# Block stage of a four-layer network: the -1 and +1 on the exponentials of k and q, on GpSimd instead of VectorE

**Profiler page.** One profiled execution on the slowest core, in us unless ns is written; L12 is line 12 of the kernel. 1 busy time (PEld: TensorE's weight loads), 2 busy tenths in 40 slices (PEclk: granted clock), 3 DMA queues, 4 the chain that ended last, 5 costly groups with the idle time before them and its releaser, 6 DMA issues. The chain is left out here.

```text
span 9994.8 us, 146761 instructions
## 1 busy us (share of the span) xinstructions
PE 8446.2 (85%) x27550; PEld 4583.5 (46%) x27550; DVE 7766.9 (78%) x50195; ACT 5840.0 (58%) x36431; POOL 0.2 (0%) x4
## 2 busy tenths in 40 slices
PE   6879588825888888888888888888888888888887
PEld 5763445413444444444444444444444444444442
DVE  4543333367888888888888888888888888888884
ACT  2113155414667666667666667666666666666661
POOL 0000000000000000000000000000000000000000
PEclk8779688858999999999999999999999999999998
DMA  0000000000000000000000000000000000000000
GB/s 26 0 17 0 8 8 10 6 0 23 26 18 18 18 18 18 26 18 18 18 18 18 26 18 18 18 18 18 26 18 18 18 18 23 21 18 18 18 10 11
DMA packets 22070, 165.23 MB, mean 17 GB/s; under 512 B 5742, under 2 KB 10134, under 8 KB 12246
## 3 DMA queue, kind: packets, MB, share of 16 engines
q1 hardware_dynamic: 17803, 152.03, 3.9%
q10 hardware_dynamic: 3403, 4.59, 0.1%
HBM read 154.50 MB, written 2.11 MB: 16 GB/s over the span
## 5 line engine op out<-in xcount | busy, mean ns | idle before, releaser
L1867 PE MATMUL scan_carr<-top_constants 128*128 128x512 f32 x12288 | 5779.5, 606 | 0.0
L1867 PEld LDWEIGHTS scan_carr<-top_constants 128*128 128x128 f32 x12288 | 2179.1, 191 | 1959.6 <-issue 1959.6
L1863 PE MATMUL scan_carr<-scan_hist,top_constants 128*128 128x32 f32 x4096 | 836.8, 287 | 794.1 <-DVE scan_hist L2007 794.1
L1860 PEld LDWEIGHTS scan_carr<-top_constants 128*128 128x128 f32 x4096 | 778.4, 190 | 1048.7 <-issue 1048.7
L1863 PEld LDWEIGHTS scan_carr<-scan_hist,top_constants 128*128 128x128 f32 x4096 | 609.2, 188 | 1021.2 <-DVE scan_hist L2007 1021.2
L1908 ACT ACTIVATE scan_in_act<-scan_to_act 128x16 f32<-128x16 f32 x2048 | 344.1, 168 | 992.9 <-DVE scan_to_act L1976 992.9
L2007 DVE SCALAR_TENSOR_TENSOR scan_hist<-scan_rec,scan_ug 128x32 f32<-128x32 f32 x2048 | 393.5, 192 | 451.6 <-ACT scan_rec L1920 367.5
L1895 ACT ACTIVATE scan_to_dve<-scan_to_act 128x16 f32<-128x16 f32 x2048 | 344.1, 168 | 680.4 <-DVE scan_to_act L1961 680.4
L1860 PE MATMUL scan_carr<-top_constants 128*128 128x32 f32 x4096 | 623.6, 234 | 69.3 <-PEq L54 69.3
L1961 DVE TENSOR_TENSOR_SCAN scan_to_act<-scan_power 128x48 f32<-128x48 f32 x2048 | 546.1, 267 | 103.5
L1974 DVE TENSOR_TENSOR scan_pairs<-scan_to_dve,scan_units 128x32 f32<-128x32 f32 x4096 | 579.1, 183 | 0.0
(11 more groups left out here) (624 smaller groups left out, 13995.3 us busy)
## 6 DMA issues: line engine op xcount, KB each, us to landing
scan_rows<-recurrence_rows SPq DMA_DIRECT2D x64, 2048.0 KB, 7.0
l_packed<-in_L_attn SPq DMA_DIRECT2D x8, 774.5 KB, 4.2
top_constants<-in_constants SPq DMA_DIRECT2D x1, 2239.0 KB, 10.9
l0f_w<-in_L_ffn_W SPq DMA_DIRECT2D x1, 2048.0 KB
l0f_w<-in_L_ffn_W ACTq DMA_DIRECT2D x1, 2048.0 KB
mod_w<-in_L_wmod SPq DMA_DIRECT2D x4, 384.0 KB, 4.8
l0a_w_in<-in_L_attn_W_in SPq DMA_DIRECT2D x1, 1160.0 KB, 5.5
top_x<-in_x ACTq DMA_DIRECT2D x1, 1024.0 KB, 10.2
```

The source lines that it names most:

```text
L1860: nc.tensor.matmul(carr[s % 2][:, 0:32], c.mean, c.eps32, start=True, stop=False)
L1863: nc.tensor.matmul(carr[s % 2][:, 0:32], c.mean, hist[b][:, r].rearrange("p c n -> p (c n)"), start=False, stop=True).then_inc(carrier, 1)
L1867: nc.tensor.matmul(carr[(s + 1) % 2][:], c.mean, c.square, start=True, stop=True)
```

**Old kernel.**

| | before |
|---|---|
| time, median of 3 runs | 10004.74 us (10004.04 to 10012.23) |
| profiled execution, its own time | 9996.79 us |
| its span in the profile | 9994.8 us |
| PE (TensorE matmul) busy | 8446.2 us (85%) |
| DVE (VectorE) busy | 7766.9 us (78%) |
| ACT (ScalarE) busy | 5840.0 us (58%) |
| POOL (GpSimd) busy | 0.2 us, 4 instructions |
| stretch 1249 to 1966 us, which holds the block stage: DVE, ACT, PE, POOL busy | 265.74, 372.21, 630.87, 0.00 us |

**Task.**

```python
def _block(x, p):
    residual = x
    q = jnp.einsum('nld,da->nla', x, Wq) + bq
    k = jnp.einsum('nld,da->nla', x, Wk) + bk
    v = jnp.einsum('nld,da->nla', x, Wv) + bv
    Q = jax.nn.elu(q) + 1.0
    K = jax.nn.elu(k) + 1.0
    KV = jnp.einsum('nsh,nsh->nh', K, v)
    Ksum = jnp.sum(K, axis=1)
    Z = 1.0 / (Q * Ksum[:, None, :] + EPS_Z)
    V = Q * KV[:, None, :] * Z
    attn = jax.nn.gelu(jnp.einsum('nla,ad->nld', V, Wo) + bo)
    x = _layernorm(attn + residual, ln1_s, ln1_b)
    residual = x
    h = jax.nn.gelu(jnp.einsum('nld,df->nlf', x, Wf1) + bf1)
    ff = jax.nn.gelu(jnp.einsum('nlf,fd->nld', h, Wf2) + bf2)
    x = _layernorm(ff + residual, ln2_s, ln2_b)
    return (x, None)
out, _ = jax.lax.scan(_block, x, params)
```

**Change tried.** The two additions on the exponentials, 32 of k and 32 of q over the eight blocks, are issued on GpSimd, with the same operands, the same waits and the same signals. VectorE keeps its waits on `k_one` and `q_one`. GpSimd has no other work in the stage and takes the chunks in order, k before q.

```diff
+            @block.gpsimd
+            def _(pool):
+                for i in range(BLOCKS):
+                    for j in range(NCH):
+                        pool.wait_ge(k_exp, 4 * i + j + 1)
+                        nc.gpsimd.tensor_scalar(lowk[j % 2][:], lowk[j % 2][:], -1.0, 1.0, ALU.add, ALU.add).then_inc(k_one, 1)
+                        pool.wait_ge(q_exp, 4 * i + j + 1)
+                        nc.gpsimd.tensor_scalar(low[:, ch(j)], low[:, ch(j)], -1.0, 1.0, ALU.add, ALU.add).then_inc(q_one, 1)
+
             @block.vector
             def _(dve):
...
                     for j in range(NCH):
                         b = j % 2
-                        dve.wait_ge(k_exp, 4 * i + j + 1)
-                        nc.vector.tensor_scalar(lowk[b][:], lowk[b][:], -1.0, 1.0, ALU.add, ALU.add).then_inc(k_one, 1)
-                        dve.wait_ge(q_exp, 4 * i + j + 1)
-                        nc.vector.tensor_scalar(low[:, ch(j)], low[:, ch(j)], -1.0, 1.0, ALU.add, ALU.add).then_inc(q_one, 1)
                         dve.wait_ge(k_one, 4 * i + j + 1)
```

**Effect.** The edit cost 0.54% of the run time.

| | before | after |
|---|---|---|
| time, median of 5 runs each | 10005.4 us (10004.04 to 10012.23) | 10059.6 us (10053.81 to 10066.71) |
| ratio | | 1.0054, 95% interval 1.0042 to 1.0066 |
| span of the profiled execution | 9994.8 us | 10061.8 us |
| DVE, ACT, POOL busy | 7766.9, 5840.0, 0.2 us | 7749.8, 5839.4, 121.4 us |

The kernel became slower by 54.2 us. The profiled spans differ by 67 us, but 12.5 us of that lie in code ahead of the block stage that the change does not touch (the weight load of the norm's first variance matmul at 1230.3 us before, 1242.8 after). From there to the same load of the next norm, behind the block stage, it is 2041.1 - 1242.8 = 798.3 us after against 1974.3 - 1230.3 = 744.0 before: +54.3 us, as much as the medians differ. The loss lies in this stage.

The account below looks back on a forecast made before the run. VectorE was taken to set the block stage's pace, 0.1 us a chunk ahead of ScalarE. Only the last chunk's +0.07 us a block counted, +0.6 us in all, giving 10006 us, range 9996 to 10030.

Parts of the forecast that it names:

- What bounds the stage: Block stage: VectorE sets the pace at 2.67 us a chunk, ScalarE behind at 2.57; adds taken off mostly become idle time.
- The duration of GpSimd's add: Adds on k and q: assumed 1.1 us each, between 0.62 and 1.3; the last product is unchanged at 1.07.
- the sum: Last chunk's effect over all blocks: +0.6 us at 1.1 us an add; by the skill's 769 ns, -5 us.
- The rule for the slower side: Block stage: above 1.28 us an add GpSimd sets the pace, costing 8X - 9.5 us a block; slower had chance 0.22.
- Everything outside stays: Code outside the block stage's chunk work: claimed unchanged, including the scan that fills most of the span.

**Why the prediction was wrong.**

**The main cause.** GpSimd took 1923 ns for an add over 128x512 that VectorE did in 425. With k and q both on it, it passes a chunk in 2 x 1.89 = 3.78 us, while the exponentials of a chunk came every 2.57 us before. So in this stage GpSimd became the engine that sets the pace: eight adds without a gap, the last q product starting only as the eighth ends. The way to the sums of a block grew from 12.96 to 18.61 us, 45.2 us over the eight blocks, out of 54.2 in all. With the adds on k alone on GpSimd (one of 1.92 us a chunk) that part was 0.73 us a block above the kernel before, and with both adds on half of the columns (two of 1.07 us a chunk) 0.31; the kernels took 10008.0 and 10005.9 us against 10000.2 for the one before, neither told apart from it by its interval.

**What bounds the stage: right in its effect, but the engine behind VectorE was not ScalarE.** The prediction said that VectorE led by 2.67 us a chunk with ScalarE right behind at 2.57, so that 0.67 us of adds taken off VectorE would mostly become idle time. The changed kernel cannot show this, since GpSimd is slower there than both; VectorE's 86.3 us of waits for it are of GpSimd's making. The two kernels in which GpSimd's adds were short enough to stay out of the way do show it. With the adds on k alone on GpSimd, VectorE's waits in this part were 35.9 us instead of 23.3, and the part up to the sums was no shorter: 13.52 us, and 13.10 with half of the columns, against 12.79. But the 2.57 us were TensorE's pace: before, ScalarE waited 0.17 us for its projections in the third and the fourth chunk, and its own work took 2.40.

**The duration of GpSimd's add: this step failed.** There was no row of GpSimd, and the prediction assumed 1.1 us by bounds from ScalarE's 0.62 and 1.3 us, an upper bound that no row supported. Measured were 1.92 us, or 1.89 from start to start. The Trainium skill, GPSIMD Engine Reference, section 3.1, gives 769 ns as the best case of a loop over 512 elements, by which the sum was an estimate of -5 us. The 1923 ns measured here are 2.5 times that, and the measurement decides. Runs at another size and with less work show how the price is made up: 256 columns took 1070 ns and 512 took 1923, so 3.33 ns a column and 217 ns fixed if it is a straight line, and one ALU operation instead of two took 1489 ns.

**The rule for the slower side: right, with the wrong chance.** The prediction said that above 1.28 us an add, half of 2.57, a block would lose eight times the add less 9.5 us. With 1.89 from start to start that is 8 x 1.89 - 9.47 = 5.65 us, as measured. With one ALU operation, 1.454 us from start to start, it gives 2.16, and 15.00 - 12.79 = 2.21 was measured. But it was worked out only up to 1.7 us, and slower by over 0.2% got a chance of 0.22, since the assumed 1.1 us was taken for safer than it was. The 10038 us that it gave for 1.7 us already lay outside its own range, which ended at 10030.

**"Everything outside stays": wrong by 8.9 us.** The part behind the sums, which the change does not touch, grew from 76.02 to 77.13 us a block. TensorE's granted clock falls to half after its idle time around the sums, in both kernels. Before, the dip was over when the first centring matmuls of the attention output came (1.02 us a pair); after the change it lay on them (1.67 us). VectorE's waits for these matmuls grew by 6.4 us over the eight blocks, and by 6.7 us for a later group, which spreads the inverse root and lies on a second dip; 4.2 us of it came back at other waits for TensorE. A fill of matmuls in the 4.53 us gap ahead of the sums alone changed nothing (77.10 us), since the idle time moved behind it. With both gaps filled these matmuls took 1.02 us again in seven of eight blocks and the part fell to 74.14 us, with the part up to the sums unchanged. That the clock can cost this much there is shown; which of the two gaps has to be filled is not, since the second was never filled alone, and the fill also removed a dip that the kernel before has itself. Nor does the part grow whenever the first pair is slow: with half of the columns on GpSimd it was slow in seven blocks of eight, and the part took 75.67 us.

**What to carry to other kernels.**

Before moving work to an engine that has no row in the profile, work out the duration at which it would itself set the pace (here 1.28 us an add), and let the chance of slower follow from how little is known of that duration. Taking work off the busiest engine can bring no more than its lead over the next one, here 0.1 us a chunk and what is left behind the last chunk; and what looks like the next engine's pace may be that of the engine it waits for, so read its waits too. When a phase gets longer and TensorE idles in it, look at the granted clock behind that phase as well: here a sixth of the loss lay there.

**What the runs showed of the hardware.**

- GpSimd's `tensor_scalar` in float32: 1923 ns for 128x512 with two ALU operations, 1489 with one, 1070 for 128x256 with two; all 64 within 7 ns in the changed kernel (1920 to 1927). With the adds on k alone, where VectorE ran its own adds beside them, they took 1921 to 1924 ns. With half of the columns, two of the 64 took 1093 and 1123 ns, the others about 1070.
- VectorE's `tensor_scalar` over 128x512 took 572 ns on average (424 to 816) beside GpSimd's adds instead of 423. Of the 32, 23 began 1.38 us or more into a GpSimd add and ended 0.28 us behind its end, to within 3 ns, whatever their start; the other 9 began 0.54 to 1.01 us into one, took 424 to 429 ns and ended well before it. The Trainium skill, SBUF — State Buffer, section "Who interferes with whom", says that of a VectorE instruction in a 2-port mode and one of GpSimd the first to issue holds the shared ports for its whole length and the other is fully blocked. The 23 look like it, the 9 do not; no run here shows in which mode they ran. VectorE's products with one input from PSUM took 742 to 751 ns in the changed kernel and 744 to 748 before. This agrees with the same section, by which an instruction with at most one input from SBUF, outside the 2-port modes, does not contend with GpSimd.
- Matmuls whose result nobody reads, put into both gaps of TensorE around the sums, shortened the stretch behind the sums by 3.0 us a block (77.13 to 74.14), with the granted clock at 1.00 for 12 us behind the sums in the block shown instead of a dip to half. In the first gap alone they changed nothing (77.10).
